# Work moved at three borders of an eight-core attention and LoRA-expert block: late constants, shallower load queue, early projections

### Which function is being tuned?

```python
def reference(x, Wq, Wk_down, Wv_down, Wk_up, Wv_up, Wo, W_base, b_base, W_router, A, B):
    # x: (4, 2048, 4096); 32 query heads, 8 key/value heads of 128
    def attn(h):
        q = (h @ Wq.T)                                   # 32 heads x 128
        k = (h @ Wk_down.T) -> latent 256 -> @ Wk_up.T   # 8 heads x 128
        v = (h @ Wv_down.T) -> latent 256 -> @ Wv_up.T   # (the reference splits the latents across heads)
        p = softmax(causal(q @ k.T / sqrt(128)))
        return (p @ v) @ Wo.T
    def ffn(h):                                          # dense base + top 2 of 8 LoRA experts, rank 16
        return h @ W_base.T + b_base + 2 * sum_e combine_e * (h @ A_e.T) @ B_e.T
    x = x + layernorm(attn(layernorm(x)))
    return x + layernorm(ffn(layernorm(x)))
```

### What does the change do?

The loads of the identity and of the causal mask move from the start of the program to the end of phase A's third group. At most four of phase A's loads are outstanding instead of eight. An exponential of one constant column is added on ScalarE after the last group's square root. The first three matmuls of head 2's query projection are placed ahead of the first score tile, and the rest of that head's projection moves up by one unit. In the forty units of heads 30 and 31, 56 matmuls of the output projection (column group 0, token tiles 0 and 1, weight units 0 to 6, banks 4 and 5) are issued, one or two per unit; phase C leaves them out.

```diff
 def consts(self):
-    SP.dma(lambda e: e.dma_start(out=self.ID[:], in_=self.id_h[:]), self.cst_sem)
-    self.cst = SP.dma(lambda e: e.dma_start(out=self.MSK[:], in_=self.msk_h[:]), self.cst_sem)
...
 def phase_a(self):
     def pace():
-        return issued[-8] if len(issued) >= 8 else None
+        return issued[-4] if len(issued) >= 4 else None
...
             hand_over(s, sum_end, tok)
             if s == 2:
+                SP.dma(lambda e: e.dma_start(out=self.ID[:], in_=self.id_h[:]), self.cst_sem, tok)
+                self.cst = SP.dma(lambda e: e.dma_start(out=self.MSK[:], in_=self.msk_h[:]), self.cst_sem)
...
     def last_group():
         spread_sums(3)
         group_out(3, *group_end(3))
+        ACT.do(lambda e: e.activation(out=self.st(23), in_=self.st(0), func=AF.Exp), self.eps)
...
 # phase_b
     for J in range(32 * NU + 2):
         h, u = divmod(J, NU)
+        if J == 0:
+            for n in range(64 // NU):
+                self.q_mm(2, n, (4, 5))
         if h < 32:
             scores(J)
             soft(J)
...
             if h + 2 < 32:
-                for n in range(64 * u // NU, 64 * (u + 1) // NU):
+                ahead = 1 if h == 0 else 0
+                for n in range(64 * (u + ahead) // NU, 64 * min(u + ahead + 1, NU) // NU):
                     self.q_mm(h + 2, n, (4, 5))
+        k = J - 30 * NU
+        if 0 <= k < 40:
+            for n in range(56 * k // 40, 56 * (k + 1) // 40):
+                self.early(n, at_tok)
         if J >= 2:
             values(J - 2)
...
+def early(self, n, at_tok):
+    u, t, c = n // 8, n // 4 % 2, n % 4
+    a = 1024 * (4 * u + c) + 128 * t
+    off = 2048 * ((64 + u) % NSLOT) + 512 * c
+    b = self.TB[t]
+    self.PE.do(lambda e: e.matmul(out=self.bk(b), lhsT=self.AT[:, a:a + 128], rhs=self.RING[:, off:off + 512],
+                                  start=(u == 0 and c == 0), stop=False),
+               self.landed[64 + u], at_tok[4 * u + c, 2], *(self.free[b] if u == 0 and c == 0 else ()), tell=False)
...
 # phase_c
     for og in range(7):
         for u in range(8):
-            for t in range(8):
+            for t in range(2 if og == 0 and u < 7 else 0, 8):
                 tok = self.dense(t, u, og, self.AT, 64, self.TB[t], ...)
```

More of the change, by code:

```diff
@@ L200, in consts @@
     def consts(self):
-        SP, DVE = self.SP, self.DVE
-        SP.dma(lambda e: e.dma_start(out=self.ID[:], in_=self.id_h[:]), self.cst_sem)
-        self.cst = SP.dma(lambda e: e.dma_start(out=self.MSK[:], in_=self.msk_h[:]), self.cst_sem)
+        DVE = self.DVE
         self.ones = DVE.do(lambda e: e.memset(self.ONE[:], 1.0))
@@ L209, in phase_a @@
     def phase_a(self):
-        PE, ACT, DVE, POOL = self.PE, self.ACT, self.DVE, self.POOL
+        PE, ACT, DVE, POOL, SP = self.PE, self.ACT, self.DVE, self.POOL, self.SP
         wkv_tok, x_tok, issued = [], {}, []
         def pace():
-            return issued[-8] if len(issued) >= 8 else None
+            return issued[-4] if len(issued) >= 4 else None
         def load_wkv(q):
@@ L405, in phase_a @@
             if s == 2:
+                SP.dma(lambda e: e.dma_start(out=self.ID[:], in_=self.id_h[:]), self.cst_sem, tok)
+                self.cst = SP.dma(lambda e: e.dma_start(out=self.MSK[:], in_=self.msk_h[:]), self.cst_sem)
+            if s == 2:
                 for k in range(2):
```

### What does the profiler show before the change?

The page is one execution under the profiler, slowest core; times in us unless marked ns, Lnnn a source line. Parts: engine busy times, 40 slices in busy tenths (PEclk is TensorE's granted clock), DMA queues, the critical chain, the costliest instruction groups (busy, mean ns, idle before and its releaser), DMA issues.

```text
span 1911.2 us, 30203 instructions; the slowest of 8 cores (1908.8 to 1911.2 us)
## 1 busy us (share of the span) xinstructions
PE 1865.3 (98%) x11432; PEld 946.6 (50%) x11432; DVE 693.3 (36%) x1483; ACT 693.4 (36%) x1026; POOL 135.7 (7%) x266
## 2 busy tenths in 40 slices
PE   6999999999999999999899999999999999999997
PEld 2444455555555555555544444444565444444454
DVE  0497744444444444444401111110773122220167
ACT  2453565666665656665700000000573000000034
POOL 2100100000000000000010000000010100000000
PEclk9999999999999999999999999999999999999998
DMA  9985162222222222222174444444587544444326
GB/s 154 171 136 93 22 112 45 45 45 45 45 45 45 46 51 49 45 46 51 28 139 77 75 75 76 75 77 85 163 193 118 92 83 75 80 79 81 61 111 242
DMA packets 46220, 161.50 MB, mean 85 GB/s; under 512 B 5248, under 2 KB 7424, under 8 KB 46080
## 3 DMA queue, kind: packets, MB, share of 16 engines
q0 software_dynamic: 36576, 125.91, 39.8%
q1 hardware_dynamic: 9504, 33.66, 5.1%
HBM read 268.66 MB, written 16.78 MB: 149 GB/s over the span
## 4 chain that ended last, share of the span: by engine, by line
PE 94%; DMA 3%; issue 1%; ACT 1%; DVE 1%; POOL 0%; DVEq 0%; ACTq 0%; POOLq 0%
PE ps L718 46%; PE ps L422 23%; PE ps L618 7%; PE ps L578 6%; PE ps L250 5%; DMA XO<-xt 3%; PE ps L640 1%; PE ps L451 1%; PE ps L869 1%; PE ps L805 1%; PE ps L913 1%; PE ps L502 1%; ACT PRB L591 1%; PE ps L1022 1%; PE ps L515 1%
## 5 line engine op out<-in xcount | busy, mean ns | idle before, releaser
L422 PE MATMUL ps<-XO,RING 128*128 128x512 bf16 x2048 | 540.2, 379 | 0.0
L591 ACT ACTIVATE PRB<-ps,ST 128x512 bf16<-128x512 f32 (+2 forms) x640 | 410.3, 644 | 272.4 <-PE ps L578 268.5
L718 PE MATMUL ps<-RING,X3T 128*128 128x512 bf16 x2048 | 457.0, 379 | 0.0
L718 PE MATMUL ps<-RING,AT 128*128 128x512 bf16 x2048 | 446.3, 379 | 0.0
L718 PEld LDWEIGHTS ps<-RING,AT 128*128 128x128 bf16 x2048 | 199.3, 98 | 235.5
L718 PEld LDWEIGHTS ps<-RING,X3T 128*128 128x128 bf16 x2048 | 198.9, 98 | 233.4
L422 PEld LDWEIGHTS ps<-XO,RING 128*128 128x128 bf16 x2048 | 193.9, 98 | 156.5 <-issue 1.0
L618 PEld LDWEIGHTS ps<-KV,PRB 128*128 128x128 bf16 x2304 | 182.1, 98 | 146.8 <-issue 3.2
L618 PE MATMUL ps<-KV,PRB 128*128 128x129 bf16 x2304 | 235.9, 221 | 0.6 <-DVE PRB L602 0.5
L578 PE MATMUL ps<-QT,KV 128*128 128x512 bf16 (+3 forms) x768 | 229.2, 326 | 3.7 <-ACT PRB L591 2.1
L738 DVE BATCH_NORM_STATS2 BN<-AU 128x6 f32<-128x512 bf16 x64 | 44.4, 694 | 354.0 <-ACT AU L735 354.0
(11 more groups left out here) (130 smaller groups left out, 1198.0 us busy)
## 6 DMA issues: line engine op xcount, KB each, us to landing
RING<-wq POOLq DMA_DIRECT2D x64, 512.0 KB, 6.3
RING<-wo POOLq DMA_DIRECT2D x64, 512.0 KB, 6.2
RING<-wb POOLq DMA_DIRECT2D x64, 512.0 KB, 6.3
out<-OUT SPq DMA_DIRECT2D x17, 512.0 KB, 2.8
XO<-xt POOLq DMA_DIRECT2D x16, 512.0 KB, 24.4
XT<-xt POOLq DMA_DIRECT2D x16, 512.0 KB, 24.5
STG<-xq SPq DMA_DIRECT2D x16, 512.0 KB, 6.0
XQR<-xq SPq DMA_DIRECT2D x16, 512.0 KB, 5.7
```

The lines of the kernel that those rows point to most:

```text
L422: tok = self.PE.do(lambda e: e.matmul(out=self.bk(banks[half]), lhsT=self.RING[:, col:col + 128], rhs=self.XO[:, 16384 * half + 512 * ic:1 ...
L591: self.exp_tok[J] = ACT.do(lambda e: e.activation(out=self.PRB[:, pb:pb + tot], in_=self.bk(J % 2, 0, tot), func=AF.Exp, bias=self.st(24 + ...
L718: ins = e.matmul(out=self.bk(b), lhsT=A[:, a:a + 128], rhs=self.RING[:, off + 512 * c:off + 512 * (c + 1)], start=(start and c == 0), stop ...
```

### How long did it take before?

| | |
|---|---|
| time, median of 3 | 1913.36 us (1912.95 to 1913.69) |
| the profiled execution: its own time | 1912.73 us |
| its span, slowest core | 1911.2 us (cores 1908.8 to 1911.2) |
| PE busy | 1865.3 us, 98% |
| ACT busy, DVE busy | 693.4 us, 693.3 us (36% each) |
| granted TensorE clock, mean by core | 0.995 to 0.997 of full |

### What was predicted before the run?

The prediction took TensorE to bound the kernel almost everywhere, with only its gaps at three borders to win: 9.5 + 1.2 + 1.5 = 12.2 us off 1913.4, so 1901.2 us, predicted as 1901 us, range 1895 to 1907.

### What happened to the run time?

The edit saved 0.51% of the run time.

The kernel takes 1903.51 us against 1913.18 us before: ratio 0.9949, 95% interval 0.9931 to 0.9967, so 9.7 us or 0.5% faster. The slowest core's span falls from 1911.2 to 1901.9 us.

The account below looks back on a forecast made before the run.

Parts of the forecast that it names:

- The start: Start of phase A, where TensorE waits 21.5 us for x: later constants and less spread between pieces give 1.5 us.
- output projection inside the last heads: Last heads: 56 output projection matmuls, 12.2 us of phase C, nearly fit into free TensorE time; 9.5 us won.
- some 12 us of free time: Last two heads: of 29.5 us for forty units, TensorE needs about 17 us, so some 12 us are free.
- 2.5 us on delayed scores: Last heads: in a queue taken in order the moved matmuls delay some scores, costing 2.5 us.
- 17 us of TensorE's time for the two heads' own attention: Last heads: value products, scores and transposes, 7%, 6% and 1% of 1911 us, give 8.4 us a head.
- The first scores: Ahead of the first scores: three early matmuls (0.65 us) and the exponential run in advance win 1.2 us.
- the first score's wait of 1.1 us: Ahead of the first scores: TensorE waited 1.1 us for the bound.
- the constants out of the way and less spread between pieces should give 1.5 us: Start: with order and rate of x's arrival nearly unchanged at four outstanding loads, these two win 1.5 us.
- the DMA engines are full from the first piece of x on: Start: DMA engines are full after the first piece's 12.1 us wait, so arrival order and rate stay nearly unchanged.
- The strongest way to a slower kernel: Phase A: four outstanding loads no longer fill the DMA engines, x comes 15 us or more later, kernel 1918 us.

### Why was the prediction right?

The change was forecast to win 12.2 us by a sum of three parts, 9.5, 1.2 and 1.5 us, and the kernel won 9.7 us, to 1903.5 us, within the range of 1895 to 1907. The direction held, and the largest part was the largest; all three terms were off, by -1.3, +0.5 and about -1.5 us, and the range of 6 us either way held the difference. The start, which was ranked second, gave nothing that the runs show.

**The main cause: output projection inside the last heads, forecast 9.5 us, measured 8.2.** With this part alone the kernel took 1904.14 us against 1912.96, a ratio of 0.9957, which is 8.2 us (8.8 between the medians). Heads 30 and 31 have no query projection left to run between their score tiles, so before the change ScalarE's exponentials, busy for 23.0 of 28 us there, and the exchange with TensorE set their pace. The 56 matmuls moved there take 12.0 us off phase C, as forecast (12.2). What was mis-sized is what they cost where they went: the forecast let them fit almost whole into some 12 us of free time and put 2.5 us on delayed scores, and the two heads became longer by 3.9 us, from 29.3 to 33.2 us on core 1. The forecast took 17 us of TensorE's time for the two heads' own attention, from shares of the chain rounded to whole per cents, and so 12 us free. With all 56 in place and nothing else changed, the heads' 33.1 us hold 12.2 us of moved matmuls and 1.9 us of waits, which leaves, as an estimate, 19.0 us for the attention and its gaps: some 10 us free, of which 1.9 still stand as waits. Whether the forecast missed these 2 us in the matmuls or in gaps that no wait records is not shown. With only 28 of the 56 the two heads took 30.0 us, so 28 matmuls cost 0.7 us and the other 28 cost 3.1: it is not a fixed delay per matmul but a store of free time that the second half uses up, until TensorE itself is the limit.

**The first scores, forecast 1.2 us, measured 1.7 in the trace.** Alone, the three query matmuls ahead of the first score and the exponential in advance gave 1911.08 us against 1912.96, 1.7 us less by the ratio, at the edge of what the runs resolve; the stretch from the first to the last query matmul became 1.7 us shorter on core 1. The forecast saw the first score's wait of 1.1 us, of which 0.4 stays (it took it for a wait for the bound, the limit that the exponentials subtract; in the kernel's text it is one for the last copies of the keys and values), and put too little on the table load of 1.28 us on ScalarE, which stood between the first ready scores and their exponentials and cost TensorE a wait of 1.0 us. That wait is gone with the load run in advance; the two edits were not run apart, so the split is read from the waits. The Trainium skill, "ScalarE: Activation LUTs", section "What ACT_TABLE_LOAD costs", gives about 1283 ns for such a load, and the trace agrees with 1.28 us; it adds a drain of about 1380 ns for every switch, which this trace doesn't show, as the first exponential began 0.02 us after the load ended.

**The start, forecast 1.5 us, no gain seen.** The step that failed is "the constants out of the way and less spread between pieces should give 1.5 us". With the later constants and the four outstanding loads alone the kernel took 1913.06 us against 1912.96. The interval of that time, 2 us either way, would still hold the 1.5 us; the traces are what speaks against them. The same paragraph of the forecast said that the DMA engines are full from the first piece of x on, and the traces agree: the queue of the loads was busy 97% of the first 60 us before and 98% with the change, 9.3 and 9.4 MB arrived, and the constants are 0.10 MB. A load landed in 12.0 us in place of 24.4 because it stood in a shorter line, and TensorE waited for x 21.0 us with the new start alone and 22.0 us in the changed kernel, against 21.7 before (means of the cores). The strongest way to a slower kernel, four loads that no longer fill the engines, did not happen for the same reason.

Alone, the three parts won 8.2, 1.7 and -0.2 us by the ratios, 9.7 together, which is what the change won; by the medians, 8.8, 1.9 and -0.1, it is 10.6. Each of these gains has an interval of 2 or 3 us either way, so the sum is confirmed no closer than that. The stretches of the traces, which agree within 0.3 us from core to core before and after, give 8.1 and 1.7. The end of phase A does not help to place the rest: its last down-projection matmul started at 167.4 us in the changed kernel (mean of the cores), at 166.7 before and at 166.2 with the new start alone, so two executions with the same start differ by 1.2 us.

### What carries over to other kernels?

Work moved into an engine's idle stretch was free here only up to what that engine had left there; put in half and all of it, and see whether the second half still wins. How much is left is not read from busy time: before the change TensorE's waits in the last heads summed to 4.3 us on core 1, yet 8.1 us were won there. A shorter line at a full DMA queue lowered the time to landing from 24.4 to 12.0 us here without bringing the bytes earlier; look at the share of the queue before the latency.

### What did the hardware show beyond that?

Matmul records overlap. The moved matmuls show 379 ns each, while sixteen such in a row, the first of phase C before the change, took 3.61 us from the first start to the last end (core 1):

```profile
952.96 3.61 PE L718 MATMUL ps<-RING,AT 128*128 128x512 bf16 x16
```

So each adds about 0.215 us, (3.61 - 0.379) / 15, and a stretch with gaps can look busy. The Trainium skill, "Perfetto Trace Analysis", section "Identifying the Most-Contended Engine", says that the busy share of matmuls is not a good measure of how close TensorE is to its limit, because pipelined instructions look smaller in the trace. The trace agrees that it is a poor measure, but the records look larger here, not smaller: before the change PE showed 26.8 of 32 us busy in these heads (924 to 956 us on core 1), and 12 us of further matmuls cost only 3.9 us.

In some executions without the moved matmuls TensorE's clock fell in heads 30 and 31. Core 1 of the run with the first scores alone (us, PE busy, PEld, DVE, ACT, POOL, granted clock, DMA share, GB/s):

```profile
924.00:926.00 2.00, 1.29 (x13) 0.65 (x10) 1.42 (x5) 1.50 (x3) 0.53 (x1) 1.00 0.00 0
926.00:928.00 2.00, 1.16 (x14) 0.85 (x14) 1.44 (x6) 1.52 (x4) 0.00 (x0) 1.00 0.95 147
928.00:930.00 2.00, 1.69 (x12) 1.37 (x13) 1.12 (x5) 0.87 (x2) 0.00 (x0) 0.54 0.62 123
930.00:932.00 2.00, 2.00 (x13) 1.16 (x11) 1.36 (x6) 1.06 (x2) 0.00 (x0) 0.60 0.00 0
932.00:934.00 2.00, 1.57 (x16) 1.05 (x16) 1.04 (x4) 1.96 (x4) 0.00 (x0) 1.00 0.01 4
```

In the 4 us ahead of the fall PE was busy for 2.45 us; then the clock was at its lower level, 1.2 GHz, for most of 4 us, and rose again after a stretch at full busy time. The heads took 30.5 us on this core in place of 29.3. Core 1 of the kernel before shows nearly the same busy time in the same two windows and no fall:

```profile
924.00:926.00 2.00, 1.35 (x13) 0.71 (x11) 1.42 (x5) 1.44 (x3) 0.53 (x1) 1.00 0.00 0
926.00:928.00 2.00, 1.16 (x14) 0.85 (x14) 1.44 (x6) 1.52 (x4) 0.00 (x0) 1.00 0.84 135
928.00:930.00 2.00, 1.61 (x17) 1.04 (x18) 1.39 (x6) 1.44 (x3) 0.00 (x0) 1.00 0.65 127
```

So these busy times alone do not tell whether the clock falls. Of the 24 cores profiled without the moved matmuls (before, first scores alone, start alone) four show such a fall in these heads, two in each of the last two profiles, and they took 30.3 to 31.1 us there; of the 24 with 28 or 56 of them none does. That the moved work prevents the fall is suggested by this, but four falls in two executions are too few to show it.
